# Transposed inputs, a written-out sequence loop, and a context split on GpSimd in a gated cross-attention kernel

## What was changed

The host gives the context a second time, transposed, and the weights, two biases and the mask in the layout that the products want. All transposes of weights and context on TensorE are gone. The loop over sequences is written out. The first sequence's transposed context is split into high and low part by ScalarE and VectorE; the others are split by GpSimd. The buffer of the probabilities no longer shares its place with the split context, and the raw transposed context shares its place with the low part. The first two key products of a sequence stand among the last units of the one before, the output product stands behind the next sequence's query, in bank 5, and the last two summary products stand between the first score units.

```diff
+CCHUNK = [(0, 400), (400, 400), (800, 400), (1200, T - 1200)]
+def load_turned(sp, a, w, b):
+    for kt in range(KT):
+        sp.dma_start(w["ctxT_raw"][:, kt, :], a["ctxT"][b, kt * P:(kt + 1) * P, :]).then_inc(w["ctxT_in"], 16)
...
             def _(sp):
-                with sp.Fori(0, B) as b:
...
+                for b in range(B):
+                    stack_keys(b, 0)
+                    stack_queries(b)
+                    stack_keys(b, 1)
+                    if b + 1 < B:
+                        sp.wait_ge(val_ready, (b + 1) * NT)
+                        load_turned(sp, a, w, b + 1)
+                        sp.wait_ge(kc_done, (b + 1) * NT)
+                        load_context(sp, a, w, b + 1)
+                        load_tokens(b + 1)
...
             def _(pe):
+                for b in range(B):
+                    for what, i in ITEMS[EARLY if b > 0 else 0:]:
...
-                            if i == 1:
-                                project_out(b)
...
+                            query(b)
+                            if b > 0:
+                                project_out(b - 1)
...
-                    summary(NT - 2)
-                    summary(NT - 1)
+                    scores(b, 0)
+                    summary(b, NT - 2)
+                    scores(b, 1)
+                    summary(b, NT - 1)
+                    for u in range(2, UNITS + LAG):
                         if u < UNITS:
-                            scores(u)
+                            scores(b, u)
                         if u >= LAG:
-                            weighted(u - LAG)
+                            weighted(b, u - LAG)
...
+                        if b + 1 < B and UNITS <= u < UNITS + EARLY:
+                            keys(b + 1, u - UNITS)
...
             def _(dve):
...
+                        if n == 0:
+                            if b > 0:
+                                head_sums(e, 1, 0)
+                            token_stats(b)
+                        if n == 1 and b > 0:
+                            head_sums(e, 1, 1)
+                            head_outputs(e, 1, 0)
...
+                        if b > 0:
+                            if 2 <= n <= 9:
+                                if n != 7:
+                                    head_outputs(e, 1, n - 1 if n < 7 else n - 2)
...
             def _(pool):
+                def split_context(b):
+                    pool.wait_ge(ctxT_in, 16 * KT * (b + 1))
+                    k = 0
+                    for c, n in CCHUNK:
+                        for kt in range(KT):
+                            pool.tensor_copy(hi_t[:, kt, c:c + n], raw_t[:, kt, c:c + n]).then_inc(next_hi, 1)
+                    for c, n in CCHUNK:
+                        for kt in range(KT):
+                            k += 1
+                            pool.wait_ge(next_hi, (b - 1) * 4 * KT + k)
+                            pool.tensor_tensor(lo_t[:, kt, c:c + n], raw_t[:, kt, c:c + n],
+                                               hi_t[:, kt, c:c + n].bitcast(F32), ALU.subtract).then_inc(next_lo, 1)
+
+                for b in range(B):
+                    token_rstd(b)
+                    query_low(b)
+                    if b > 0:
+                        delta_rstd(b - 1)
+                        residual(b - 1)
+                    if b + 1 < B:
+                        split_context(b + 1)
```

More of the change, by code:

```diff
@@ L157, in _ @@
             def _(sp):
[L158 to L178, removed]
+                sp.dma_start(nat[:, 0], halves(a["wk0T"])).then_inc(raw_in[0], 16)
+                load_turned(sp, a, w, 0)
+                for i in (1, 2):
+                    sp.dma_start(nat[:, i], halves(a[RAWS[i]])).then_inc(raw_in[i], 16)
@@ L202, in _ @@
[L202 to L225, removed]
@@ L227, in bank @@
-            def bank(i, n=BANK):
-                return ps[:, i * BANK:i * BANK + n]
+            HI = ((w["wk0_hi"][:, :, :], w["wk0_lo"][:, :, :]),
+                  (w["wvk_hi"][:, :, 0:D], w["wvk_lo"][:, :, 0:D]),
+                  (w["wvk_hi"][:, :, D:2 * D], w["wvk_lo"][:, :, D:2 * D]))
             @block.scalar
             def _(act):
[L232 to L237, removed]
+                for i in range(len(RAWS)):
+                    act.wait_ge(raw_in[i], 16)
+                    act.copy(HI[i][0], nat[:, i]).then_inc(hi_done, 1)
+                act.wait_ge(rows_in, 16 * len(vecs))
@@ L258, in _ @@
-                dve.wait_ge(turned, 5)
-                dve.tensor_copy(w["wv1"][:, :, :].rearrange("p k d -> p (k d)"), bank(4))
-                dve.wait_ge(rows_in, 16 * (len(vecs) + col_parts))
+                dve.memset(w["ctx"][:, :, D:D + 1], 1.0)
+                for i in range(len(RAWS)):
+                    dve.wait_ge(hi_done, i + 1)
+                    dve.tensor_tensor(HI[i][1], nat[:, i], HI[i][0].bitcast(F32), ALU.subtract)
+                dve.wait_ge(rows_in, 16 * len(vecs))
@@ L288, in bank, with use @@
         return ps[:, i * BANK:i * BANK + n]
-    USES = [("turn", i) for i in range(8)] + [
-        ("key", 0), ("key", 1), ("val", 0), ("key", 2), ("val", 1), ("key", 3), ("val", 2), ("xturn", 0), ("val", 3),
-        ("val", 4), ("query", 0), ("val", 5), ("val", 6), ("key", 4), ("val", 7), ("key", 5), ("val", 8), ("key", 6),
-        ("val", 9), ("key", 7), ("val", 10), ("val", 11), ("val", 12)]
-    USE = {u: n for n, u in enumerate(USES)}
-    PER = [len(range(s, len(USES), 4)) for s in range(4)]
+    ITEMS = [("key", 0), ("key", 1), ("val", 0), ("key", 2), ("val", 1), ("key", 3), ("val", 2), ("xturn", 0), ("val", 3),
+             ("val", 4), ("query", 0), ("val", 5), ("val", 6), ("key", 4), ("val", 7), ("key", 5), ("val", 8), ("key", 6),
+             ("val", 9), ("key", 7), ("val", 10), ("val", 11), ("val", 12)]
+    EARLY = 2
+    PLACE = {u: n for n, u in enumerate(ITEMS)}
+    PER = [len(range(s, len(ITEMS), 4)) for s in range(4)]
+    OUT_BANK = 5
+    def use(b, what):
+        n = PLACE[what]
+        return n % 4, b * PER[n % 4] + n // 4, b * PER[n % 4] + n // 4 + 1
     with ExitStack() as stack:
@@ L306, in attention @@
         qf = m.sb("qf", [P, KT * S], F32)
-        qpart = [m.sb(f"qpart{i}", [P, KT * S], F32R) for i in range(PARTS)]
+        qhi = m.sb("qhi", [P, KT * S], F32R)
+        qpart = (qhi[:, :].bitcast(F32), qf[:, :])
         ek = m.sb("ek", [P, 2, D], F32)
@@ new lines, in load_tokens, with stack_keys @@
+                def load_tokens(b):
+                    sp.dma_start(x_in[:, :, :], a["x"][b].rearrange("(n p) d -> p n d", p=P)).then_inc(x_loaded, 16)
+                def stack_keys(b, half):
+                    for q, (c, n) in enumerate(KWRITE):
+                        sp.wait_ge(klo_done, b * 4 + half * 2 + q + 1)
+                        for i in range(PARTS):
+                            for r in range(2):
+                                sp.dma_start(kparts_dram[half, r, :, i, :, c:c + n].rearrange("e x t -> x e t"),
+                                             kpart[i][r * WIDE:(r + 1) * WIDE, c:c + n].bitcast(F32).unsqueeze(1)
+                                             .to_broadcast([WIDE, PARTS, n])).then_inc(kpart_out, 16)
+                    sp.wait_ge(kpart_out, b * 256 + 128 * half + 128)
+                    sp.dma_start(kstk[:, half * HPAIRS:(half + 1) * HPAIRS, 0:T].bitcast(F32),
+                                 kparts_dram[half].rearrange("r e i (d m) t -> (r e i d) m t", m=HPAIRS)
+                                 ).then_inc(kstk_in[half], 16)
@@ new lines, in split_product, with wait_bank @@
+                def split_product(out, lhs, rhs):
+                    n = 0
+                    for kt in range(KT):
+                        for x, y in ((0, 0), (0, 1), (1, 0)):
+                            mm = pe.matmul(out, lhs(x, kt), rhs(y, kt), start=(n == 0), stop=(n == 3 * KT - 1))
+                            n += 1
+                    return mm
+                wk = (w["wk0_hi"], w["wk0_lo"])
+                wvk = (w["wvk_hi"], w["wvk_lo"])
+                cT = (hi_t, lo_t)
+                def wait_bank(b, what):
+                    s, before, _ = use(b, what)
+                    if b > 0 and PLACE[what] < 4:
+                        pe.wait_ge(exp_done, (b - 1) * UNITS + UNITS - 1 + s // 2)
+                    if before > 0:
+                        pe.wait_ge(bank_free[s], before)
+                    return s
@@ new lines, in keys @@
+                def keys(b, i):
+                    mt, (c, n, _) = i // 4, KCHUNK[i % 4]
+                    s = wait_bank(b, ("key", i))
+                    if b == 0 and i < 4:
+                        pe.wait_ge(first_lo, KT * (i + 1))
+                    if b > 0 and i == 0:
+                        pe.wait_ge(next_lo, b * KT * 4)
+                    split_product(bank(s, n), lambda x, kt: wk[x][:, kt, mt * P:(mt + 1) * P],
+                                  lambda y, kt: cT[y][:, kt, c:c + n]).then_inc(key_ready, 1)
```

(216 more changed lines are left out.)

422 lines of the change are left out of this document (109 added, 313 removed).

## The program it belongs to

```
q = proj(LN(x), Wq0, bq0);  k = proj(ctx, Wk0, bk0);  v = proj(ctx, Wv0, bv0)
scores = clip(q @ k.T / 4, -50, 50);  masked scores -> -50
x1 = x + tanh(g) * LN(rs * (softmax(scores) @ v @ Wo.T + bo))
k1, v1 = split(ctx @ Wkv1.T)            # second layer, same ctx
phi(k1) = where(k1 > 0, k1 + 1, exp(k1));  kv = phi(k1).T @ v1;  ksum = sum(phi(k1))
```

## Baseline

| item | value |
|---|---|
| profiled execution's own time | 1670.11 us |
| its span | 1668.5 us |
| TensorE busy | 1434.5 us, 86% |
| VectorE busy | 1027.2 us, 62% |
| ScalarE busy | 868.8 us, 52% |
| GpSimd busy | 356.6 us, 21% |
| mean granted clock of TensorE | 0.915 |
| DMA, mean over the span | 121 GB/s |

### One profiled run, no edit

How to read it: one execution, slowest core, us unless ns; L and a number is a source line. 1 busy time by engine, 2 the same in 40 slices (tenths; PEclk the granted TensorE clock), 3 DMA queues, 4 the chain that set the end, 5 groups by cost and what they waited for, 6 DMA issues and landing times. The chain is left out here.

```text
span 1668.5 us, 29017 instructions
## 1 busy us (share of the span) xinstructions
PE 1434.5 (86%) x10141; PEld 1036.8 (62%) x10149; DVE 1027.2 (62%) x1890; ACT 868.8 (52%) x1233; POOL 356.6 (21%) x345
## 2 busy tenths in 40 slices
PE   4998999989989999899898469999899998666663
PEld 4746648457466485574663458888788887444442
DVE  5586585675865766758658534444454655377876
ACT  2493683864935837639468124333233333365654
POOL 2102002001020020010100225545354554211111
PEclk9999999999999999999999569999999999777775
DMA  4833806618338066083380544553525251100000
GB/s 116 273 135 98 307 23 204 221 33 262 132 114 309 5 196 229 22 270 134 90 306 25 156 113 108 117 123 77 131 67 129 70 131 38 42 6 13 6 13 13
DMA packets 116362, 202.46 MB, mean 121 GB/s; under 512 B 47301, under 2 KB 87822, under 8 KB 114222
## 3 DMA queue, kind: packets, MB, share of 16 engines
q1 hardware_dynamic: 114494, 196.47, 39.3%
q0 software_dynamic: 1776, 4.60, 0.9%
HBM read 135.46 MB, written 65.57 MB: 120 GB/s over the span
## 5 line engine op out<-in xcount | busy, mean ns | idle before, releaser
L630 ACT ACTIVATE probs<-ps 128x1024 f32<-128x1024 f32 (+1 forms) x416 | 412.1, 1029 | 37.3 <-PE ps L547 37.0
L782 DVE TENSOR_SCALAR probs<-probs,prob_max 128x1024 f32<-128x1024 f32 (+1 forms) x416 | 305.0, 738 | 92.5 <-ACT probs L630 84.5
L560 PE MATMUL ps<-probs,vaug 128*32 128x256 f32 (+1 forms) x3328 | 267.6, 396 | 2.5 <-DVE probs L782 2.5
L547 PEld LDWEIGHTS ps<-qstk,kstk 64*128 64x128 f32 (+1 forms) x1664 | 121.4, 182 | 172.7 <-ACT probs L630 157.6
L1237 DVE TENSOR_TENSOR hu<-sg,wb 128x512 f32<-128x512 f32 x96 | 98.2, 1023 | 206.4 <-ACT sg L1115 197.1
L547 PE MATMUL ps<-qstk,kstk 64*128 64x256 f32 (+1 forms) x1664 | 207.3, 329 | 10.4 <-ACT probs L630 10.4
L1282 POOL TENSOR_TENSOR h_lo<-hw,h_hi 128x512 fp32r<-128x512 f32 x96 | 125.8, 1310 | 224.0 <-ACT h_hi L1117 224.0
L1117 ACT CAST h_hi<-hw 128x512 fp32r<-128x512 f32 x96 | 59.7, 621 | 198.7 <-DVE hw L1241 198.7
L839 POOL TENSOR_SCALAR mv_x<-mv_x 128x2 f32<-128x2 f32 x8 | 1.8, 220 | 662.4 <-DVE mv_x L711 662.4
L602 ACT ACTIVATE ek<-ps 128x256 f32<-128x256 f32 (+1 forms) x104 | 39.9, 384 | 167.1 <-PE ps L441 167.1
L1032 PE MATMUL ps<-whi_d,h_hi 128*128 128x256 f32 x392 | 112.3, 287 | 6.0 <-POOL h_lo L1282 6.0
(11 more groups left out here) (263 smaller groups left out, 2884.8 us busy)
## 6 DMA issues: line engine op xcount, KB each, us to landing
kstk<-kparts SPq DMA_DIRECT2D x16, 3202.0 KB, 11.7
kparts<-kpart SPq DMA_DIRECT2D x64, 400.5 KB, 5.4
kparts<-kpart SPq DMA_DIRECT2D x64, 400.0 KB, 6.0
ctx<-ctx SPq DMA_DIRECT2D x9, 1536.0 KB
wb<-wT_rows SPq DMA_DIRECT2D x34, 384.0 KB, 5.3
wb<-wT_rows SPq DMA_DIRECT2D x34, 256.0 KB, 5.0
qparts<-qpart SPq DMA_DIRECT2D x64, 128.0 KB, 8.8
qstk<-qparts SPq DMA_DIRECT2D x16, 512.0 KB, 4.3
```

Of the source, the lines that this page charges most:

```text
L547: mm = pe.matmul(ps[0:n, c:c + S], kstk[rows, h // 2, t * P:t * P + n], qstk[rows, h // 2, :], start=True, stop=True)
L560: mm = pe.matmul(ps[32 * j:32 * j + 32, c:c + S], vaug[0:n, t, h * VW:h * VW + 32], probs[0:n, u % PROBS, COL[j]:COL[j] + S], start=(t == ...
L630: act.activation(probs[0:n, u % PROBS, :], ps[0:n, c:c + 2 * BANK], ACT.Exp).then_inc(exp_done, 1)
L782: dve.tensor_scalar(probs[0:n, u % PROBS, :], probs[0:n, u % PROBS, :], PROB_MIN, w["prob_max"][0:n, bass.ds(b * NT + u % UH // 2, 1)], AL ...
```

## Expected

TensorE was taken to set the pace but idle at seams: 1667 - 101 (seams 84, first sequence about 17) + 58 for the split = 1624, stated as 1628 us for a colder TensorE clock; range 1575 to 1672.

## Measured

The edit saved 4.6% of the run time.

The changed kernel takes 1590.17 us, the median of four runs (1588.64 to 1592.65), against 1667.29 us before in the same comparison. The ratio is 0.9535, with a 95% interval of 0.9509 to 0.956: 77 us, or 4.6%, faster. The forecast was 1628 us, in a range of 1575 to 1672.

A forecast was written before the change was run, and what follows sets the result against it.

The forecast's parts named there:

- Seams: 12 us each, 84 us in all: Between two sequences: removing TensorE's idle time and work there saves 12 us at each of seven seams, 84 us.
- 15.5 us for the stretch itself: Last three weighted units to first value product: 19.8 us shrinks to about 4.3, so 15.5 us go.
- its 3.3 us: The output product, moved out of the seam, returns later and takes back 3.3 us a seam.
- The interleaved summaries: Summary products placed between score units save 1.4 us a seam.
- VectorE's crowded first items: VectorE's first items, now holding sums and reciprocals, give back about 1.5 us of each seam's gain.
- The start: 17 us: First sequence loses its transposes, part of the setup and an empty output product, about 17 us.
- part of the setup: Setup time the first sequence was to lose, within the about 17 us; no size of its own.
- The split: 58 us of cost: Score stage: GpSimd's 16 split operations a sequence hold up VectorE's clip, about 8 us, seven times: 58 us.
- The copies: GpSimd's eight split copies a sequence, estimated at 0.6 us each, cost their units 0.4 us each.
- A subtraction: GpSimd's eight split subtractions a sequence take about 1.0 us each, alternate with the clip and cost some 0.8 us each.
- The lag: Score stage: the three units of lag absorb 2 us of the split's cost a sequence.
- The strongest way to end slower: Copies slow as subtractions and TensorE at half clock: split costs 17 us each, 119 in all, 1685 us; slower: 0.14.

## Looking back

### Why the direction was right and the gain was twice the forecast

The main cause of the 77 us is that TensorE, which sets the pace, no longer stands idle or waits on a half-made context between two sequences. The stretch from a sequence's fourth-last weighted unit to the next one's first value product fell from 19.8 to 4.7 us, and seven periods of 111.4 us became 101.9.

Its parts, in us:

| part | a seam | in all | from |
|---|---|---|---|
| turn of the hardware loop gone | -3.8 | -26.5 | the kernel before with only its loop written out |
| transposes of the context gone | -2.7 | -19.2 | the changed kernel with them put back |
| wait for rounding and subtraction behind them | -3.3 | -23 | the trace: 6.1 us from the first transpose to the first key, less 2.8 for the transposes |
| wait of the output product | -1.1 | -7.5 | the trace: 9.1 us in seven waits before, 1.6 after |
| waits of the first score units, filled by summary products | -1.0 | -7 | the trace: 0.88 and 0.42 us before, 0.31 after |
| gap ahead of the last weighted unit, filled by the early keys | -0.5 | -3.2 | the changed kernel with the keys put behind the last unit |
| split on GpSimd added | +2.6 | +17.9 | the changed kernel with the split cut to 8 of each 400 columns |
| first sequence | | -10.8 | the trace |
| sum | -9.8 | -79 | measured: -9.5 a period, -77 in all |

The parts marked as from the trace were read and not isolated by a run, and the row of the early keys is within the measurement's reach. The sum misses the measured gain by 2 us, which stays open.

**Seams: 12 us each, 84 us in all.** Right in mechanism and close in size. Without the split the measured gain is 9.5 + 2.6, about 12.1 us a seam. The prediction said that TensorE sets the pace, and the trace after bears it out: from 77.2 to 790.3 us it is busy for 693.6 of 713.1 us, at a granted clock of 1.00. That the size came so close is in part luck. The prediction's 15.5 us for the stretch itself were 15.1, and the output product takes its 3.3 us again as it said. The interleaved summaries saved 1.0 us and not 1.4. The 1.5 us that VectorE's crowded first items were to give back did not come: TensorE waits 0.2 us there, in front of the output product. These terms as measured make 12.6 us. The early keys matter little: putting them behind the last unit again costs only 3.2 us, within the measurement's reach. What had to move is the output product. With that product back in the seam the kernel took 1658.1 us, 67.9 more, since TensorE then waited 7.7 us for VectorE's sums and reciprocals and ran the product in 6.4 us instead of 3.7. In the kernel before, those sums were hidden behind the loop's turn and the transposes; once these are gone, they are the new wait wherever the product stays in the seam. That run also made the reciprocals in one piece, and does not separate the two.

**The start: 17 us.** Too much by 6. The first key product comes 6.6 us earlier (24.67 us, 31.30 before) and from it to the first value product are 3.9 us (24.67 to 28.54) instead of 7.1 (31.30 to 38.40), since the output product of a sequence that did not exist is gone; the keys themselves are slower there (0.54 us a product instead of 0.35, and the trace does not show why). That is 9.9 of the measured 10.8 us. The "part of the setup" did not come. The attention's first operation on ScalarE starts at 22.91 us, and the setup ended no earlier than before: VectorE waited 6.2 us in it for the last weight load, which lies behind the context in the queue.

**The split: 58 us of cost.** This step failed, and it is the reason why the kernel gained twice the forecast 39 us. With GpSimd's operations cut to 8 of each 400 columns the kernel took 1572.3 us, so the split costs 17.9 us, 2.6 a sequence instead of 8. The direction of it held. A GpSimd operation and the clip do hold each other up; with every subtraction made twice the kernel took 35.8 us more. Three sizes were wrong, two of them too high. (The forecast's own terms, eight times 0.8 + 0.4 less 2, make 7.6 us a sequence and 53 in all, not 58.)

- The copies cost nothing. Priced at 0.4 us each, 3.2 a sequence, they left the units at 1.0 us in the trace: VectorE has a quarter of each unit free, and eight copies fit in 6.5 us beside seven clips.
- A subtraction and what VectorE does in a unit take 1.45 us together, not 0.74 + 1.0. The durations shown for two operations that do not meet may not be added. The excess over a unit is 0.45 us, not 0.8: eight make 3.6 us, not 6.4.
- The lag was worth less than 2 us, about 1.0. It hid the first three subtractions from TensorE (the first four in the mildest sequence); then six units took 8.55 us instead of 6.0, close to the 2.6 us that the run measured.

The Trainium skill, in "SBUF — State Buffer", section "Who interferes with whom", states that GpSimd and a VectorE operation in a two-port mode lock each other out for a whole instruction, and that a VectorE operation with two inputs in SBUF contends with a GpSimd operation that reads SBUF. The trace agrees that they delay each other (a VectorE product with two inputs, of 0.68 us, took 1.53). But the durations that a trace shows do not simply add: by an estimate from the clip's 0.74 us and about 1.0 us for a subtraction (1.30 us for 512 columns, scaled to 400) a unit would have been over 1.7 us, and it was 1.45. Which part of a shown duration keeps the other engine out is not shown by any run here.

**The strongest way to end slower: TensorE at half clock while the units are spread out.** It did not happen in the changed kernel: waits of 0.38 us in 1.45 left the granted clock at 1.00. It did appear when the subtractions were doubled: the stretch after a 1.8 us wait has a granted clock of 0.77. The forecast had taken 4 us for it.

**The DMA stays hidden.** Right. The DMA traffic grew from 202 to 214 MB, and TensorE's longest waits in the periods name VectorE and ScalarE only.

For the loop's turn, the Trainium skill, in "Runtime: NRT & Kernel Launch", section "Instruction fetch mechanics", says that a taken branch outside the prefetched pages makes the engine fetch its code before it goes on. No run here separates this from other costs of a loop's end; the row says only that TensorE sat 3.7 us with no releaser in sight, and that writing the loop out removed 26.5 us.

### What to carry to other kernels

Look at the seam between two passes of a loop as at a stage of its own: here it was 18% of a period and held five things in a row, none of which the mean busy share (86%) shows. One part can pay by itself: the loop's turn alone gave 26.5 us. But what the parts hid has to be moved as well. With turn and transposes gone and the output product left in the seam the kernel took 1658.1 us, more than the 1641.7 of the kernel before with its turn gone and its transposes still there (the first of the two also has the split, 17.9 us). And price two engines that hold each other up by their pitch where they meet in a trace, not by the sum of their durations, and take off the free time of the one that matters and the lag of the pipeline. Look at more than one pass: one sequence of the seven lost 2.0 us to late units, the other six 2.6.

### What the runs showed of the hardware

- The turn of a hardware loop over about 870 matmuls and as many weight loads of TensorE cost 3.8 us a pass, what followed it included: writing it out took off 26.5 us in seven passes, 23.2 of them idle time. Behind 3.7 us of idle time, 25 transposes took 4.88 us, at a granted clock of 0.50 to 0.64; behind a busy stretch, 26 took 2.96 at 1.00. The Trainium skill, in "TensorE: Matmul & The Clock Gate", section "Part 1: The HAM clock gate", has the lower clock as the default and activity as what lifts it, and these two rows agree.
- A GpSimd copy of 400 fp32 columns takes between 0.51 and 1.07 us beside the clips, and a subtraction at least 1.48; in a row of subtractions they keep step with the clips at 1.45 us. One VectorE product with two inputs in SBUF took 1.53 us behind such a subtraction, 0.68 alone.
